# A recurrence that runs on through its time blocks, with mixture-of-experts work fitted between its steps

## The diff under test

The recurrence, the experts and all that lies between them run on one clock of ticks, one recurrence step a tick. Experts of a block start 128 + 48 ticks after that block's first step and take 8 ticks a unit. Normalisation, routing, turning, projections and gates, which stood between blocks of steps, are given fixed ticks inside the next block's steps, and the gate tables get a second buffer. ScalarE copies the output products out of PSUM with the token's weight as scale, and GpSimd adds the four copies of a unit to the sums; VectorE did both in one operation. The sigmoids of the gates are computed as tanh of half the argument, with the halves folded into the tables, so that only the softmax's exponential needs another activation table. The diff, cut (operations that only changed their buffers are left out):

```diff
...
         N_LOADS, N_LOADS_E, N_ZERO = 12, 3, 9
         GB = B // 4
         UNITS = GB * E
         SPU = P // UNITS
+        DELAY = 48
+        TICKS = NB * P + DELAY + P + 3 * SPU
+
+        def unit(s, behind):
+
+            q = s - P - DELAY - SPU * behind
+            j, m, c = q // P, q % P // SPU, q % SPU
+            return (j, m, c) if 0 <= j < NB else (None, None, None)
...
+            def p_rsqrt(n, part):
+                rsqrt(2 * GB * n + part, 4, p_var, p_summed, p_eps, p_rs, p_rstd)
+
+            def whole_z(n, h):
+                rows = z[:, n % 2, 0:P, 4 * h:4 * h + 4]
+                pool.wait_ge(zc_sb, GB * n + h + 1)
+                pool.tensor_scalar(rows, rows, 0.5, 0.5, ALU.mult, ALU.add).then_inc(zh_sb, 1)
+
+            def accumulate(j, m):
+                acc = accs[:, j % 2, 4 * (m // E):4 * (m // E) + 4, :]
+                pool.wait_ge(weighed, UNITS * j + m + 1)
+                pool.wait_ge(acc_sb, UNITS * j + m)
+                pool.wait_ge(base_sb, j + 1)
+                pool.tensor_tensor(acc, acc, part_sum[:, m % 2, :, :], ALU.add).then_inc(acc_sb, 1)
...
+            for s in range(TICKS):
+                i, t = s // P, s % P
+                if i + 1 < NB and t < 64 and t % 16 == 6:
+                    p_rsqrt(i + 1, t // 16)
+                if 1 <= i <= NB and t in (8, 21):
+                    rsqrt(2 * (i - 1) + (t > 8), B, var, summed, eps_in, rs, rstd)
+                if 2 <= i <= NB and t == 74:
+                    rsqrt(i - 2, B, r_var, r_summed, r_eps, r_rs, r_rstd)
+                if 2 <= i <= NB and t == 82:
+                    add_experts(i - 2)
+                if i + 1 < NB and t in (98, 102):
+                    whole_z(i + 1, t == 102)
+                j, m, c = unit(s, 2)
+                if c == 7:
+                    accumulate(j, m)
+            rsqrt(NB - 1, B, r_var, r_summed, r_eps, r_rs, r_rstd)
...
             def up(j, m):
-
                 M = UNITS * j + m
+                pe.wait_ge(xTs_sb, GB * j + GB)
                 for c in range(HCH):
-                    if m:
-                        pe.wait_ge(hid_sb, HCH * M + c - HCH + 1)
...
             def down(j, m):
                 M = UNITS * j + m
                 pe.wait_ge(hid_sb, HCH * (M + 1))
-                pe.wait_ge(acc_sb, M - 1 if m else M)
-                if m == 1:
-                    pe.wait_ge(biased, j + 1)
+                pe.wait_ge(weighed, max(0, M - 1))
...
-            def products(j):
-
-
-                up(j, 0)
-                for m in range(1, UNITS - 1):
-                    up(j, m)
-                    if m == 2:
-                        biases(j)
-                    down(j, m - 1)
-                    if m == 1:
-                        turn_weights(j)
-                up(j, UNITS - 1)
...
-            def time_block(i, first=False, last=False):
-                if not first:
-                    products(i - 1)
-                turn_states(i)
-                if not first:
-                    down(i - 1, UNITS - 2)
-                    down(i - 1, UNITS - 1)
-                if not last:
-                    project(i + 1)
-                logits(i, last)
...
+            for s in range(TICKS):
+                i, t = s // P, s % P
+                j, m, c = unit(s, 0)
+                if c == 0:
+                    up(j, m)
+                j, m, c = unit(s, 1)
+                if c == 4:
+                    down(j, m)
+                if 1 <= i <= NB:
+                    if t == 0:
+                        turn_states(i - 1)
+                    if t == 27:
+                        turn_tokens(i - 1)
+                    if t == 32:
+                        logits(i - 1)
+                    if t == 51:
+                        turn_weights(i - 1)
+                    if t == 55:
+                        biases(i - 1)
+                if i + 1 < NB:
+                    if t in (66, 70):
+                        turn_x(i + 1, t == 70)
+                    if t in (74, 86):
+                        project_z(i + 1, t == 86)
+                    if t in (78, 90):
+                        project_r(i + 1, t == 90)
+                    if t in (82, 94):
+                        project_c(i + 1, t == 94)
 
...
+            def gate_z(n, h):
+                act.wait_ge(z_ps, GB * n + h + 1)
+                act.wait_ge(zs_sb, max(0, (n - 1) * (P + 1)))
+                act.activation(z[:, n % 2, 0:P, 4 * h:4 * h + 4].rearrange("p t b -> p b t"),
+                               ps[:, bank(n, 2 + 3 * h, T_N + h), :].rearrange("p (b t) -> p b t", b=4), ACT.Tanh,
+                               bias=bz_half[:, :], scale=0.5).then_inc(z_sb, 1)
+
+            def gate_r(n, h):
+                act.wait_ge(r_ps, GB * n + h + 1)
+                act.wait_ge(linked, max(0, (n - 1) * (P + 1)))
+                act.activation(mul[:, n % 2, 0:P, 4 * h:4 * h + 4, A_].rearrange("p t b -> p b t"),
+                               ps[:, bank(n, 3 + 3 * h, T_N + 1 - h), :].rearrange("p (b t) -> p b t", b=4), ACT.Tanh,
+                               bias=br_half[:, :], scale=0.5).then_inc(r_sb, 1)
...
-            def steps(i, first, last):
-
-
-                for t in range(P):
-                    act.wait_ge(linked, i * (P + 1) + t + 1)
-                    act.activation(add[:, t + 1, :, H_], link[:, t, :, A_], ACT.Tanh).then_inc(h_sb, 1)
-                    if not first and t % 2:
-                        gelu(i - 1, t // SPU, t % SPU // 2)
-                    if not first and t == 2 * SPU - 1:
-                        copy_weights(i - 1)
-                    if not first and t == 3 * SPU - 1:
-                        copy_biases(i - 1)
-                    if not last and t < 64 and t % 16 == 4:
-                        p_square(2 * GB * (i + 1) + t // 16)
...
+            def weigh(j, m, t):
+                M = UNITS * j + m
+                if t == 0:
+                    act.wait_ge(down_ps, M + 1)
+                    act.wait_ge(acc_sb, max(0, M - 1))
+                    act.wait_ge(wt_sb, j + 1)
+                op = act.activation(part_sum[:, m % 2, t, :], ps[:, T_D + m % 2, P * t:P * t + P], ACT.Copy,
+                                    scale=wt[:, j % 2, 4 * (m // E) + t, m % E:m % E + 1])
+                if t == 3:
+                    op.then_inc(weighed, 1)
+
+            def step(i, t):
+                act.wait_ge(linked, i * (P + 1) + t + 1)
+                act.activation(add[:, i % 2, t + 1, :, H_], link[:, t, :, A_], ACT.Tanh).then_inc(h_sb, 1)
...
             def exps(i):
+                act.preload_act_table_set("exp_and_others")
                 act.wait_ge(lshift, i + 1)
                 act.activation(flat(ex[:, :, :]), flat(lgt[:, :, :]), ACT.Exp).then_inc(expd, 1)
+                act.preload_act_table_set("gelu_and_others")
 
...
-            def time_block(i, first=False, last=False):
-                steps(i, first, last)
-                act.preload_act_table_set("sigmoid_and_others")
-                square(2 * i)
-                if not last:
-                    copy_x(i + 1)
-                    gates(i + 1, 0)
-                square(2 * i + 1)
-                if not last:
-                    gates(i + 1, 1)
-                copy_xs(i)
-                if not first:
-                    r_square(i - 1)
-                act.preload_act_table_set("natural_log_exp_and_others")
-                exps(i)
-                act.preload_act_table_set("gelu_and_others")
...
+            for s in range(TICKS):
+                i, t = s // P, s % P
+                if i < NB:
+                    step(i, t)
+                j, m, c = unit(s, 0)
+                if c is not None and c % 2:
+                    gelu(j, m, c // 2)
+                j, m, c = unit(s, 2)
+                if c is not None and c % 2 == 0:
+                    weigh(j, m, c // 2)
+                if i + 1 < NB and t < 64 and t % 16 == 4:
+                    p_square(i + 1, t // 16)
+                if 1 <= i <= NB:
+                    if t in (3, 17):
+                        square(2 * (i - 1) + (t > 3))
+                    if t in (30, 31):
+                        copy_tokens(i - 1, t - 30)
+                    if t == 38:
+                        exps(i - 1)
+                    if t == 53:
+                        copy_weights(i - 1)
+                    if t == 58:
+                        copy_biases(i - 1)
+                if 2 <= i <= NB and t == 70:
+                    r_square(i - 2)
+                if i + 1 < NB:
+                    if t in (68, 72):
+                        copy_x(i + 1, t == 72)
+                    if t in (76, 88):
+                        gate_z(i + 1, t == 88)
+                    if t in (80, 92):
+                        gate_r(i + 1, t == 92)
+                    if t in (84, 96):
+                        candidate(i + 1, t == 96)
             r_square(NB - 1)
...
+            def tables(n, h):
```

(170 more changed lines are left out.)

335 lines of the change are left out of this document (125 added, 210 removed).

## What the kernel has to compute

```python
def _L1_attn_ref(x, u, W, b, gamma, beta):
    LN_EPS = 1e-05
    B, T, D = x.shape
    mean = jnp.mean(x, axis=-1, keepdims=True)
    var = jnp.var(x, axis=-1, keepdims=True)
    xn = (x - mean) * jax.lax.rsqrt(var + LN_EPS) * gamma + beta
    proj = jnp.einsum('btd,ed->bte', xn, W) + b
    cand, g_z, g_r = jnp.split(proj, 3, axis=-1)
    z = jax.nn.sigmoid(g_z)
    r = jax.nn.sigmoid(g_r)

    def step(s, inp):
        c_t, z_t, r_t = inp
        h_tilde = jnp.tanh(c_t + r_t * (u * s))
        s_new = z_t * s + (1.0 - z_t) * h_tilde
        return (s_new, s_new)
    s0 = jnp.zeros((B, D), dtype=x.dtype)
...
def _L1_ffn_ref(x, Wg, bg, W1, b1, W2, b2):
    D = 128
    H = 512
    E = 8
    K = 2
    B, S = (4, 256)
    B_, S_, D_ = x.shape
    xt = x.reshape(-1, D_)
    logits = xt @ Wg + bg
    scores = jax.nn.softmax(logits, axis=-1)
    topk_probs, topk_idx = jax.lax.top_k(scores, K)
    h = jnp.einsum('nd,edh->enh', xt, W1) + b1[:, None, :]
    h = jax.nn.gelu(h, approximate=False)
    eo = jnp.einsum('enh,ehd->end', h, W2) + b2[:, None, :]
    eo = jnp.transpose(eo, (1, 0, 2))
    sel = jnp.take_along_axis(eo, topk_idx[:, :, None], axis=1)
    out = jnp.einsum('nk,nkd->nd', topk_probs, sel)
    return out.reshape(B_, S_, D_)
...
x = x + _layernorm(_L1_attn_ref(_layernorm(x, axis=-1), L1_attn_u, L1_attn_W, L1_attn_b, L1_attn_gamma, L1_attn_beta), axis=-1)
x = x + _layernorm(_L1_ffn_ref(_layernorm(x, axis=-1), L1_ffn_Wg, L1_ffn_bg, L1_ffn_W1, L1_ffn_b1, L1_ffn_W2, L1_ffn_b2), axis=-1)
```

## Where the time went without the edit

| | |
|---|---|
| time, median of 3 (us) | 1811.21 (1808.32 to 1811.58) |
| profiled execution: its time (us) | 1811.8 |
| profiled execution: span (us) | 1810.0 |
| TensorE busy over the span | 1503.5 us (83%) |
| VectorE busy | 1178.7 us (65%) |
| ScalarE busy | 1040.6 us (57%) |
| GpSimd busy | 576.7 us (32%) |
| mean granted TensorE clock, share of full speed | 0.923 |
| first recurrence block (us from the span's start) | about 1147 to 1222 |
| last expert products end | about 1794 |

### Profiler output for the unedited kernel

One profiled execution on the slowest core, in us unless ns is written; L12 is line 12 of the kernel. 1 busy time (PEld: TensorE's weight loads), 2 busy tenths in 40 slices (PEclk: granted clock), 3 DMA queues, 4 the chain that ended last, 5 costly groups with the idle time before them and its releaser, 6 DMA issues. The chain is left out here.

```text
span 1810.0 us, 35811 instructions
## 1 busy us (share of the span) xinstructions
PE 1503.5 (83%) x12721; PEld 1037.6 (57%) x12785; DVE 1178.7 (65%) x2829; ACT 1040.6 (57%) x2356; POOL 576.7 (32%) x599
## 2 busy tenths in 40 slices
PE   5888848999998898999999794207997998997996
PEld 3666625666666455666666452104774775675674
DVE  3677736888887465888888564676767756656312
ACT  3666627888877335888788332435555555553432
POOL 4676755545544124455455122001001101000000
PEclk9899969999999999999999997557998998998998
DMA  2000020000000000000000003000000000000000
GB/s 57 2 2 2 2 59 1 2 2 2 2 2 2 27 1 14 2 2 2 2 2 2 1 1 100 1 0 1 1 1 13 1 1 1 13 1 1 12 1 12
DMA packets 20317, 15.85 MB, mean 9 GB/s; under 512 B 5850, under 2 KB 17452, under 8 KB 20140
## 3 DMA queue, kind: packets, MB, share of 16 engines
q1 hardware_dynamic: 20140, 13.55, 2.6%
HBM read 11.45 MB, written 2.10 MB: 7 GB/s over the span
## 5 line engine op out<-in xcount | busy, mean ns | idle before, releaser
L609 POOL TENSOR_TENSOR lt_t_sin<-lt_raw,lt_rot 128x512 f32<-128x512 f32 x128 | 160.2, 1274 | 302.7 <-ACT lt_raw L821 290.6
L1257 PEld LDWEIGHTS ps<-re_w,re_hid 128*128 128x128 f32 x2048 | 238.4, 193 | 27.9 <-issue 16.9
L1383 ACT ACTIVATE re_hid<-ps,re_b 128x512 f32<-128x512 f32 x256 | 173.4, 677 | 136.0 <-PE ps L1245 135.7
L1245 PE MATMUL ps<-re_xTs,re_w 128*128 128x512 f32 x512 | 243.4, 619 | 7.1 <-ACT re_hid L1383 7.1
L1257 PE MATMUL ps<-re_w,re_hid 128*128 128x128 f32 x2048 | 239.7, 276 | 0.6 <-DVE re_accs L1536 0.6
L1391 ACT ACTIVATE re_add<-re_link 128x8 f32<-128x8 f32 x512 | 108.7, 212 | 119.1 <-DVE re_link L1553 116.0
L1553 DVE TENSOR_TENSOR_SCAN re_link<-re_mul,re_add 128x24 f32<-128x24 f32 x512 | 105.5, 206 | 94.6 <-ACT re_add L1391 69.3
L1536 DVE SCALAR_TENSOR_TENSOR re_accs<-ps,re_wt,re_accs 128x128 f32<-128x128 f32 x256 | 82.9, 345 | 124.1 <-PE ps L1257 112.9
L1245 PEld LDWEIGHTS ps<-re_xTs,re_w 128*128 128x128 f32 x512 | 96.2, 199 | 109.7 <-issue 94.5
L618 POOL TENSOR_TENSOR lt_t_cos<-lt_t_cos,lt_t_sin 128x1024 f32<-128x1024 f32 x64 | 151.7, 2370 | 9.2
L849 ACT ACTIVATE lt_prob<-lt_prob 128x512 f32<-128x512 f32 x128 | 80.6, 630 | 100.8 <-DVE lt_prob L981 100.8
(11 more groups left out here) (234 smaller groups left out, 3319.9 us busy)
## 6 DMA issues: line engine op xcount, KB each, us to landing
re_w<-L_ffn_W_dram SPq DMA_DIRECT2D x1, 2048.0 KB, 9.3
out_dram<-X SPq DMA_DIRECT2D x4, 512.0 KB, 3.2
X<-L_attn_x_dram SPq DMA_DIRECT2D x3, 512.0 KB
lt_wqkv<-L_ffn_wqkv_dram SPq DMA_DIRECT2D x2, 768.0 KB, 5.1
lt_w<-L_ffn_w_dram SPq DMA_DIRECT2D x2, 341.0 KB
lt_rot_base<-const_rot_dram SPq DMA_DIRECT2D x1, 512.0 KB, 4.2
lt_wo<-L_ffn_wo_dram SPq DMA_DIRECT2D x2, 256.0 KB, 5.1
X<-L_attn_x_dram SPq DMA_DIRECT2D x1, 384.0 KB, 5.5
```

Of the source, the lines that this page charges most:

```text
L609: pool.tensor_tensor(t[:, :, :, to], u[:, :, :, frm], r[:, :, to].unsqueeze(2).to_broadcast([P, 2, LH, half]), ALU.mult)\
L1245: pe.matmul(ps[:, T_U + c, :], w1[:, m % E, P * c:P * c + P], xTs[:, 4 * P * (m // E):4 * P * (m // E) + 4 * P], start=True, stop=True)\
L1257: mm = pe.matmul(ps[:, T_D + m % 2, P * t:P * t + P], hid[:, m % 2, c, P * t:P * t + P], w2[:, m % E, c, :], start=(c == 0), stop=(c == HC ...
L1383: act.activation(hid[:, m % 2, c, :], ps[:, T_U + c, :], ACT.Gelu, bias=b1[:, m % E, c:c + 1])\
```

## Forecast, written ahead of the run

The prediction took TensorE as the bound, with ScalarE setting the step as much after the first GELU; its terms reached 1807 us, plus 7 us for waits gave 1814 us, range 1782 to 1848 in 8 cases of 10.

## On the chip

The kernel needs nearly the same time, 0.23% less.

The changed kernel takes 1808.2 us (median of 17 runs, 1802.67 to 1812.8) beside 1811.21 us for the kernel before, also of 17: a ratio of 0.9977, with a 95% interval of 0.9966 to 0.9988. It is faster, by 3 us. The profiled execution spans 1806.4 us (before 1810.0).

What follows compares the result with a forecast made beforehand.

Steps and rivals of the forecast that it cites:

- the last term: Added to the summed 1807 us for the whole kernel: 7 us for waits between in-order engines, giving 1814 us.
- block 0: First block of the recurrence: estimated to grow from 75 us to 85 us with the next gates inside.
- 48 steps: Steps of the second block before experts may start: estimated at 50 us with their insertions.
- two blocks of steps beside experts: After the first GELU near 1282 us, two blocks of 133 us each, reaching 1549 us.
- 80 more steps: Steps following the two blocks beside experts, after 1549 us: 72 us.
- the last block's routing and experts: After the 80 steps: 52 us for the last block's routing beside six units, then 116 us for the last block.
- a tail: End of the kernel, after the last block: 18 us.
- The trade: Between blocks, TensorE's 36 us idle are nearly all that can be won; in exchange experts start 48 steps into block two.
- The start: Start of the experts: first GELU near 1282 us, where full products ran from 1258 us before.
- A block beside experts: Steps with experts: 93 us a block plus about 40 us of insertions, 133 us against 128 us of TensorE work.
- The moved weighing: Beside experts, the evicting multiply leaves VectorE; ScalarE's weighing copy was estimated at 0.3 us.
- The other side: Whole kernel: insertions hide in GELU steps, TensorE never starves, end near 1793 us; faster had chance 0.40.

## Looking back

### Why the prediction was wrong

The forecast was 1814 us and rather slower; the kernel takes 1808.2 us, 0.23% less than before (interval 0.12 to 0.34%). The time lies in the range; the side was missed.

- **What failed: the last term.** The forecast added block 0, 48 steps, two blocks of steps beside experts, 80 more steps, the last block's routing and experts, and a tail, to 1807 us. To it 7 us were added "for waits between in-order engines", with no row behind them. The profiled execution spans 1806.4 us and took 1808.2 us, so 1.2 us were needed, not 7. Without the term the forecast would have been faster than the 1811 us of the kernel before; the term alone carried it to the other side. The waits exist, but they lie inside the blocks beside experts, and terms that were too large elsewhere had already paid for them.
- **Errors that cancelled.** From one start of experts to the next 133 us were forecast twice; the steps show 140.4 and 134.7 us, 9 us more in all. Against that the first GELU came at 1278.3 us and not 1282 (block 0 with the gates took 81.8 us, forecast 85), the 80 more steps took 69.7 us (72), from the last step at 1623.2 us to the last output product at 1788.8 us it took 165.6 us (168), and the tail took 17.6 us (18). That the terms met the measured end within a microsecond is in good part luck.
- **The trade was read rightly, and it is the cause of the outcome.** The change closes the gaps in which TensorE stood between blocks: first to last output product takes 495.2 instead of 534.2 us, 39 us less. Of these, 22 us are idle time (36 to 14 us). The other 17 us are fewer busy microseconds, which the forecast did not count when it took the idle time for nearly all that can be won: in and behind the gaps TensorE had been granted 0.50 of full speed, and it was busy for 35.5 us at that level before and for 6.7 us after. Two products of a gate took 2.05 us at 0.50 and 1.02 us at full speed in the changed kernel, so half of the difference, about 14 of the 17 us, is an estimate of what the clock accounts for. The change pays with a later start: block 0 takes 6.3 us more, the way from its end to the first output product 27.3 us more, and the tail 1.3 us more. What is left is 4 us. With experts 40 instead of 48 steps behind the start came 12.4 us earlier, and the time from the first scan to the end was 8.3 us shorter.
- **The start.** Its time was forecast well, its cause was not all seen: on TensorE's queue the second unit's products stand behind the turned weights and the biases, which wait for the routing. With those two placed six ticks later the time from the first scan to the end was 7.8 us shorter, and the kernel took 1801.05 us (ratio to the kernel before 0.9923, 0.9894 to 0.9952).
- **A block beside experts.** The weighing copy was put at 0.3 us and takes 0.361 us, which is 4 us in the 64 copies of a block. A step was taken at its old length, but GpSimd's sums, 1.27 us each, hold 32 of the scans to 1.1 to 1.3 us: all scans together are 32.5 us longer. With the sum cut to one column, which leaves out most of the sum, the scans were short again, the time from the first scan to the end was 10.1 us shorter, and the kernel took 1797.35 us (0.99, 0.9868 to 0.9932).
- **The moved weighing.** It was listed as a relief for VectorE, with ScalarE's copies as its price. In the old order it is a loss: with ScalarE weighing and GpSimd summing the kernel took 1819.05 us (ratio 1.0035, 1.0011 to 1.006). In the new order with VectorE weighing as before it took 1803.89 us (0.9957, 0.9933 to 0.9981), faster than the kernel before and not clearly different from the changed kernel (0.9977, 0.9966 to 0.9988). The new order is what gains.
- **The other side.** It was named as 1793 us, should TensorE never starve. In the changed kernel TensorE still stood for 14 us beside experts. With GpSimd's sums cut in quarters, a 40-step delay and the states turned ahead of a unit's products it stood for 7 us, and the kernel took 1790.8 us (0.9842, 0.9812 to 0.9872).

Left open are two things. GpSimd's sums cut in quarters brought the scans' mean back to 0.22 us and shortened the time from the first scan to the end by only 4.5 to 4.9 us, half of what one column gave, and no run tells where the rest goes. And the third part of the change, sigmoids computed as tanh, was not run by itself. The table load that it drops lasted 1.28 us a block, and ScalarE then stood for another 2.2 to 3.6 us until VectorE's result was there, so little of the gain can come from that load; this is argued, not shown.

### What to carry to other kernels

When work is woven into a serial chain to close an engine's gaps, count the later start of the first item along with the gaps: here 39 us were gained beside the products and 35 us lost before and behind them, and the order of one engine's queue at the start was worth 8 us alone. Count what a gap does to the granted clock as well: TensorE's busy time fell by 17 us with the gaps. Add no allowance that no row supports, least of all one as large as the difference being forecast. Before work is moved to GpSimd, look at what VectorE does meanwhile: a VectorE operation on the critical chain that reads two SBUF tiles may stand until GpSimd's operation ends.

### What the runs showed of the hardware

- A 128x24 scan of 0.21 us that starts inside a 1.27 us GpSimd sum of two SBUF tiles ends 0.07 us after the sum. The weighing on VectorE, which reads PSUM and SBUF, took 345 ns in both orders, but no such sum ran beside it in either, so these runs do not show whether it would wait.
- GpSimd's sum took 1.27 us for 512 columns, 0.45 us for 128, and 0.21 us for 4, each the median: cutting it in quarters raised its total from 84 to 126 us.
- The first scan, behind two sublayers that are the same everywhere, started from 1140.7 to 1157.3 us in the profiles of fourteen kernels. Differences of a few microseconds are better read from the first scan on than in one run's total.
- In the kernel before, TensorE's granted clock fell to 0.50 while it stood for 6.0, 6.0 and 11.8 us between blocks, and stayed there for 10.2, 13.7 and 17.1 us, of which TensorE worked for 9.1, 11.3 and 10.4 us.
- In the changed kernel, TensorE was granted a mean of 0.56 of full speed (2.4 GHz) in the 65 us ahead of the first output product, so mostly its lower level of 1.2 GHz; it was busy for 25 us of them, and for 15 of the 82 us before. Behind, it was granted 0.99. Eight matmuls that turn expert weights took 1.87 us there and 1.04 us in the kernel with the later biases, behind a unit's hidden products.
